# Leftover tokens of a routed block: eight placed token blocks replaced by 32 gathered slots

## What was changed

The places go. The six experts with the most tokens are loaded at once. The first two run on all tokens as before. Every token that chose an expert outside the first two gets a number, its slot, from 1 to 32; products of the normalised tokens with a 0/1 matrix of 32 columns gather these tokens, already turned, and their gates. The other four listed experts run on all 32 slots, each in a strip of 32 rows of the result. The results are summed over the experts, turned, and added through the turned 0/1 matrix into the two banks that hold the shared expert's sums. These banks are therefore read later, after the return. The general loop runs if the slots or the listed experts do not suffice.

```diff
-            for i in range(DENSE):
-                load_expert(i, dense[i])
-            sp.wait_ge(places_ready, 3)
...
-            for j in range(PLACES):
-                load_expert(DENSE + j, placed[j])
+            for i in range(LISTED):
+                load_expert(i, listed[i])
...
+            def gather_picked():
...
+                for b in range(B):
+                    nc.tensor.matmul(pick_bank[:, 0:SLOTS], x2g[:, b, 0:D], slot_hot[:, b, :], start=(b == 0), stop=(b == B - 1))
+                for b in range(B):
+                    r = b % STRIPS
+                    last = nc.tensor.matmul(pick_bank[SLOTS * r:SLOTS * (r + 1), SLOTS:SLOTS + E], slot_hot[:, b, :], x2g[:, b, D:D + E],
+                                            start=(b < STRIPS), stop=(b >= STRIPS), tile_position=(0, SLOTS * r), skip_group_check=True)
+            def turn_slots():
...
+                for i in range(4):
+                    last = nc.tensor.matmul(bank[Y_BANK[1]][0:2 * SLOTS, i * P:(i + 1) * P],
+                                            slot_hot_bf[:, i, :, :].rearrange("p t s -> p (t s)"), ident_bf[:, :], start=True, stop=True)
+            def pick_up():
...
+                nc.tensor.matmul(pick_bank[:, 2 * P:2 * P + 1], pick_spread[:, :, :].rearrange("p r s -> p (r s)"), ones_mat[:, 0:1],
+                                 start=True, stop=True)
...
+                for r in range(STRIPS):
+                    last = nc.tensor.matmul(pick_bank[SLOTS * r:SLOTS * (r + 1), 0:2 * P], pickedT, tile_w[:, DENSE + r, 0:2 * P],
+                                            start=True, stop=True, tile_position=(0, SLOTS * r))
+            def pick_down():
...
+                for r in range(STRIPS):
+                    last = nc.tensor.matmul(pick_bank[:, 0:SLOTS], tile_w[:, DENSE + r, 2 * P:3 * P], pick_hidT[:, SLOTS * r:SLOTS * (r + 1)],
+                                            start=(r == 0), stop=(r == STRIPS - 1))
+            def return_picked():
...
+                for i in range(4):
+                    for t in range(2):
+                        rows = slice(SLOTS * t, SLOTS * (t + 1))
+                        last = nc.tensor.matmul(bank[SUM_BANK[t]][:, i * P:(i + 1) * P], slot_hotT[rows, i, :], pick_y[rows, :],
+                                                start=False, stop=True, tile_position=(SLOTS * t, 0), skip_group_check=True)
```

TensorE's order after the shared chunk 11 (`rank_rows` is one column, `turn_pick_hid` and `turn_pick_y` are one transpose each):

```diff
+            share_up(14)
+            rank_rows()
+            share_down(12)
+            share_up(15)
+            share_down(13)
+            gather_picked()
             dense_up(0, 0)
+            turn_slots()
+            share_down(14)
             dense_up(0, 1)
+            pick_up()
+            share_down(15)
             dense_up(0, 2)
+            turn_pick_hid()
             dense_down(0, 0)
             dense_up(0, 3)
+            pick_down()
...
             dense_down(0, 1)
+            dense_up(1, 0)
+            turn_pick_y()
+            dense_down(0, 2)
+            dense_up(1, 1)
+            dense_down(0, 3)
+            return_picked()
+            dense_up(1, 2)
+            dense_down(1, 0)
+            dense_up(1, 3)
+            dense_down(1, 1)
+            dense_down(1, 2)
+            dense_down(1, 3)
```

VectorE's order from the second dense expert on:

```diff
+            add_first(3)
+            add_summed(0)
+            add_summed(1)
+            share(SECOND + 2)
+            add_second(0)
+            share(SECOND + 3)
+            for g in range(1, G):
                 add_second(g)
```

More of the change, by code:

```diff
@@ L80, in flamingo_block @@
         expert_back = sb("expert_back", [P, E])
-        pair_back = sb("pair_back", [P, B, E])
+        before = sb("before", [P, P], BF16)
+        ident_bf = sb("ident_bf", [P, P], BF16)
+        slot_number = sb("slot_number", [P, SLOTS])
+        slot_ident = sb("slot_ident", [P, SLOTS])
+        over_weight = sb("over_weight", [P, 8])
         kq_sum = sb("kq_sum", [P, 1])
@@ L139, in flamingo_block @@
         dense_gate = sb("dense_gate", [P, DENSE * B])
+        picked = sb("picked", [P, SLOTS + E])
+        pickedT = picked[:, 0:SLOTS]
+        pick_part = sb("pick_part", [P, STRIPS, E])
+        pick_gate = sb("pick_gate", [P, STRIPS])
+        pick_spread = sb("pick_spread", [P, STRIPS, SLOTS])
+        pick_silu = sb("pick_silu", [P, P])
+        pick_hid = sb("pick_hid", [P, P])
+        pick_hidT = sb("pick_hidT", [P, P])
+        pick_yT = sb("pick_yT", [P, 2, SLOTS])
+        pick_y = sb("pick_y", [2 * SLOTS, D])
+        slot_hotT = sb("slot_hotT", [2 * SLOTS, 4, P])
+        unlisted = sb("unlisted", [P, E])
+        late = sb("late", [P, B])
         left = sb("left", [P, B, E])
@@ L156, in flamingo_block @@
         shared_loaded = sem("shared_loaded")
-        w_loaded = [sem(f"w_loaded{i}") for i in range(DENSE + PLACES)]
+        w_loaded = [sem(f"w_loaded{i}") for i in range(LISTED)]
         stored = sem("stored")
@@ L210, in flamingo_block @@
         gates_ready = sem("gates_ready")
+        listed_expert_ready = sem("listed_expert_ready")
+        listed_hot_ready = sem("listed_hot_ready")
         dense_hot_ready = sem("dense_hot_ready")
         dense_part_ready = sem("dense_part_ready")
-        dense_expert_ready = sem("dense_expert_ready")
-        places_ready = sem("places_ready")
         count_ready = sem("count_ready")
+        pick_consts_ready = sem("pick_consts_ready")
+        scored_ready = sem("scored_ready")
+        running_ready = sem("running_ready")
+        rank_done = sem("rank_done")
+        slot_ready = sem("slot_ready")
+        slot_hot_ready = sem("slot_hot_ready")
+        slot_hot_bf_ready = sem("slot_hot_bf_ready")
+        picked_done = sem("picked_done")
+        picked_ready = sem("picked_ready")
+        pick_spread_ready = sem("pick_spread_ready")
+        pick_up_done = sem("pick_up_done")
+        pick_silu_ready = sem("pick_silu_ready")
+        pick_hid_ready = sem("pick_hid_ready")
+        pick_hid_turned = sem("pick_hid_turned")
+        pick_hidT_ready = sem("pick_hidT_ready")
+        pick_yT_done = sem("pick_yT_done")
+        pick_yT_ready = sem("pick_yT_ready")
+        pick_y_turned = sem("pick_y_turned")
+        pick_y_ready = sem("pick_y_ready")
+        slot_hot_turned = sem("slot_hot_turned")
+        slot_hotT_ready = sem("slot_hotT_ready")
+        pick_returned = sem("pick_returned")
         up_done = sem("up_done")
@@ L279, in _ @@
             sp.wait_ge(count_ready, 1)
-            pairs = sp.value_load(pair_count[0:1, 0:1], min_val=0, max_val=B * E)
-            with sp.If(pairs > PLACES):
+            pairs = sp.value_load(pair_count[0:1, 0:1], min_val=0, max_val=OVER_MAX)
+            with sp.If(pairs > SLOTS):
                 for e in range(E):
@@ L352, in _ @@
             pool.tensor_scalar(ebias_half[:, :], ebias, 0.5, None, ALU.add).then_inc(route_consts_ready, 1)
+            pool.affine_select(out=before[:, :], in_=ones_mat[:, :], compare_op=ALU.is_gt, fill=0.0,
+                               base=0, pattern=[[1, P]], channel_multiplier=-1).then_inc(pick_consts_ready, 1)
+            pool.tensor_copy(ident_bf[:, :], ident[:, :]).then_inc(pick_consts_ready, 1)
+            pool.iota(slot_number[:, :], pattern=[[1, SLOTS]], base=1, channel_multiplier=0,
+                      allow_small_or_imprecise_dtypes=True).then_inc(pick_consts_ready, 1)
+            pool.tensor_tensor(slot_ident[:, :], ident[:, 0:SLOTS], ident[:, SLOTS:2 * SLOTS], ALU.add).then_inc(pick_consts_ready, 1)
+            for i in range(2, STRIPS):
+                pool.wait_ge(pick_consts_ready, 2 + i)
+                pool.tensor_tensor(slot_ident[:, :], slot_ident[:, :], ident[:, i * SLOTS:(i + 1) * SLOTS], ALU.add)\
+                    .then_inc(pick_consts_ready, 1)
+            pool.memset(over_weight[:, 0:DENSE], -1.0).then_inc(pick_consts_ready, 1)
+            pool.memset(over_weight[:, DENSE:8], 0.0).then_inc(pick_consts_ready, 1)
+            pool.wait_ge(pick_consts_ready, 4 + STRIPS)
+            pool.memset(over_weight[:, LISTED:LISTED + 1], float(2 * SLOTS)).then_inc(pick_consts_ready, 1)
             inverse_deviation2(1)
@@ L474, in _ @@
             squash(bank[0])
-            for k in range(9, CHUNKS):
+            for k in range(9, SHARED):
+                silu(k)
+            act.wait_ge(picked_done, 1)
+            nc.scalar.copy(picked[:, :], pick_bank[:, 0:SLOTS + E]).then_inc(picked_ready, 1)
+            silu(FIRST)
+            act.wait_ge(slot_hot_turned, 1)
+            nc.scalar.copy(slot_hotT[:, :, :].rearrange("p b s -> p (b s)"), bank[Y_BANK[1]][0:2 * SLOTS, :]).then_inc(slot_hotT_ready, 1)
+            silu(FIRST + 1)
+            act.wait_ge(pick_up_done, 1)
+            nc.scalar.activation(pick_silu[:, :], pick_bank[:, 0:P], ACT.Silu).then_inc(pick_silu_ready, 1)
+            act.wait_ge(pick_hid_turned, 1)
+            nc.scalar.copy(pick_hidT[:, :], pick_bank[:, 0:P]).then_inc(pick_hidT_ready, 1)
+            silu(FIRST + 2)
+            silu(FIRST + 3)
```

(158 more changed lines are left out.)

194 lines of the change are left out of this document (85 added, 109 removed).

## What the kernel has to compute

```python
x = x + tanh(g_xattn) * attention(ctx, layernorm(x))          # 8 x 128 tokens, D = 128
xf = layernorm(x)
scores = sigmoid(xf @ router_w)                               # 16 experts
_, top_idx = top_k(scores + expert_bias, 2)
gates = sum(one_hot(top_idx, 16) * top_scores[..., None], -2)
shared = (silu(xf @ shared_w1) * (xf @ shared_w2)) @ shared_w3
for e in range(16):
    routed += (silu(xf @ w1[e]) * (xf @ w2[e])) @ w3[e] * gates[:, e]
return x + tanh(g_ffn) * (shared + routed)
```

## Baseline

| | |
|---|---|
| median of 3 runs | 61.34 us (61.33 to 61.95) |
| profiled execution, its own time | 61.8 us |
| its span | 59.9 us |
| TensorE matmuls busy | 55.4 us, 92% of the span |
| VectorE busy | 40.6 us, 68% |
| ScalarE busy | 23.9 us, 40% |
| GpSimd busy | 19.3 us, 32% |
| share of TensorE in the chain that ended last | 68% |
| expert weights, each | 192.0 KB, 3.9 us to landing |

### One profiled run, no edit

How to read it: one execution, slowest core, us unless ns; L and a number is a source line. 1 busy time by engine, 2 the same in 40 slices (tenths; PEclk the granted TensorE clock), 3 DMA queues, 4 the chain that set the end, 5 groups by cost and what they waited for, 6 DMA issues and landing times.

```text
span 59.9 us, 1246 instructions
## 1 busy us (share of the span) xinstructions
PE 55.4 (92%) x357; PEld 47.8 (80%) x357; DVE 40.6 (68%) x170; ACT 23.9 (40%) x72; POOL 19.3 (32%) x43
## 2 busy tenths in 40 slices
PE   4997899999999999999999999999999999999900
PEld 1355598877989999996699999999999999899700
DVE  0038979999893979422189889992676756779840
ACT  0522747886899342254542222222333222223100
POOL 4704059998307979960030442000000000000000
PEclk9999999999999999999999999999999999999999
DMA  0699991000000000000000002259697000000354
GB/s 0 155 274 268 349 365 45 0 0 0 0 16 0 0 0 0 0 0 0 5 0 0 0 0 58 82 146 293 151 331 263 0 0 0 16 0 0 88 145 117
DMA packets 5270, 4.75 MB, mean 79 GB/s; under 512 B 400, under 2 KB 5136, under 8 KB 5264
## 3 DMA queue, kind: packets, MB, share of 16 engines
q1 hardware_dynamic: 4688, 4.26, 22.7%
q10 hardware_dynamic: 576, 0.41, 3.0%
HBM read 4.15 MB, written 0.52 MB: 78 GB/s over the span
## 4 chain that ended last, share of the span: by engine, by line
PE 68%; DVE 13%; DMA 9%; SPq 3%; issue 2%; ACT 1%; DVEq 0%
PE bank L837 18%; PE bank L838 17%; PE bank L851 12%; DMA x_sb<-in_x_dram 9%; PE bank L864 4%; PE bank L981 3%; PE bank L991 3%; PE bank L982 3%; DVE xn L517 3%; DVE final L643 2%; DVE stats L501 2%; PE bank L809 2%; SPq L252 2%; SPq L251 2%; PE bank L815 1%
## 5 line engine op out<-in xcount | busy, mean ns | idle before, releaser
L429 ACT ACTIVATE silu_t<-bank 128x256 f32<-128x256 f32 x28 | 10.8, 385 | 23.6 <-PE bank L838 19.7
L615 DVE TENSOR_TENSOR hid<-silu_t,bank 128x256 f32<-128x256 f32 x28 | 11.5, 416 | 7.7 <-ACT silu_t L429 4.2
L851 PEld LDWEIGHTS bank<-shared_sb,hid 128*128 128x128 f32 x64 | 9.4, 191 | 1.1 <-issue 0.4
L851 PE MATMUL bank<-shared_sb,hid 128*128 128x128 f32 x64 | 9.8, 277 | 0.0
L837 PE MATMUL bank<-x2nT,shared_sb 128*128 128x256 f32 x32 | 9.6, 383 | 0.0
L838 PE MATMUL bank<-x2nT,shared_sb 128*128 128x256 f32 x32 | 9.5, 379 | 0.0
L838 PEld LDWEIGHTS bank<-x2nT,shared_sb 128*128 128x128 f32 x32 | 6.1, 190 | 0.8
L501 DVE BATCH_NORM_STATS2 stats<-x_sb 128x6 f32<-128x128 f32 x8 | 1.9, 284 | 4.4 <-DMA x_sb<-in_x_dram 4.4
L864 PE MATMUL bank<-tile_w,hid 128*128 128x128 f32 x32 | 4.8, 278 | 0.1
L837 PEld LDWEIGHTS bank<-x2nT,shared_sb 128*128 128x128 f32 x32 | 4.8, 191 | 0.1
L837 PE MATMUL bank<-x2nT,tile_w 128*128 128x256 f32 x16 | 4.9, 385 | 0.0
(11 more groups left out here) (117 smaller groups left out, 100.8 us busy)
## 6 DMA issues: line engine op xcount, KB each, us to landing
tile_w<-in_routed_w_dram SPq DMA_DIRECT2D x10, 192.0 KB, 3.9
shared_sb<-in_shared_w_dram SPq DMA_DIRECT2D x1, 768.0 KB, 6.7
out_dram<-final SPq DMA_DIRECT2D x3, 128.0 KB, 1.9
x_sb<-in_x_dram SPq DMA_DIRECT2D x2, 128.0 KB, 4.1
ctx_sb<-in_ctx_dram SPq DMA_DIRECT2D x2, 128.0 KB, 4.1
x_sb<-in_x_dram SPq DMA_DIRECT2D x1, 256.0 KB, 5.1
ctx_sb<-in_ctx_dram SPq DMA_DIRECT2D x1, 256.0 KB, 5.4
params<-in_attn_params_dram ACTq DMA_DIRECT2D x1, 201.0 KB, 3.0
```

The source lines that it names most:

```text
L429: nc.scalar.activation(silu_t[:, k % 3, :], bank[UP_BANK[k % 3]][:, 0:256], ACT.Silu).then_inc(silu_ready, 1)
L615: nc.vector.tensor_tensor(hid[:, k % 3, :], silu_t[:, k % 3, :], bank[UP_BANK[k % 3]][:, 256:512], ALU.mult)\
L851: last = nc.tensor.matmul(dst[:, c * P:(c + 1) * P], hid[:, k % 3, i * P:(i + 1) * P], w3s[:, j, :], start=(j == 0 and c == 0), stop=(j == ...
```

## Timing with the edit

Run time went up by 1.4%.

The changed kernel is slower: the ratio of its time to that of the kernel before is 1.0137, with a 95% interval of 1.0088 to 1.0187. It took 62.20 and 62.36 us, against 61.33 to 61.41 us in most runs of the kernel before. Four of the changed kernel's six runs (63.54 to 64.42 us, which puts the median of all six at 63.55 us) and one of six of the kernel before (63.35 us) fell into a slower state that the ratio leaves out, and what sets this state was not shown. The profiled execution took 62.36 us, with a span of 60.5 us against 59.9 us.

A forecast was written before the change was run, and what follows sets the result against it. TensorE was taken to set the time where the change acts. 6.1 us coming in against 5.36 us removed gave plus 0.7 us on 61.34 us, with nothing for the end: 62.0 us, range 60.6 to 63.1.

The forecast's parts named there:

- the gather: Slot path on TensorE: 16 records of 32 moving columns, each still loading 128 weight columns, to cost about 1.7 us.
- What is removed, 5.36 us: Four place chunks leave TensorE, each 0.90 us of up products plus 0.44 us of down records: 5.36 us saved.
- What comes in, 6.1 us: All new slot-path work on TensorE, from gather to return, to cost 6.1 us together.
- the gates, rank and spread columns: Slot path on TensorE: the products for gates, rank and spread columns to cost 0.7 us.
- the turned slot matrix: Slot path on TensorE: turning the 0/1 slot matrix to cost 0.4 us.
- the strips' up products: Slot path on TensorE: up products in four column strips to cost 0.64 us, like the router's eight strip records.
- the down products: Slot path on TensorE: the records of eight down products to cost 0.9 us.
- the return: Slot path on TensorE: adding results back through half-height weights to cost 1.3 us.
- The two transposes: Slot path on TensorE: two full transposes to cost 0.22 us each, taken from 0.44 us for two.
- The chain of small steps: Slot path's steps through ScalarE and VectorE, interleaved with dense chunks of 1.3 us, expected to be mostly hidden.
- The end, "I put nothing on this": Two 512-column sums now just ahead of the last final additions: nothing in the likeliest case, up to 0.6 us in the upper range.
- The strongest other way, 60.3 us: Narrow products' weight loads hide, records cost their moving columns, new work about 4.3 us; faster by over 1% had chance 0.28.

## Looking back

### Why the prediction came out nearly as it stood

The prediction said 62.0 us, slower, from 61.34 us. The kernel took 62.2 to 62.4 us, a ratio of 1.0137 (1.0088 to 1.0187). In the traces the change costs 0.65 us of TensorE's time and 0.44 us at the end, and 0.23 us was gained ahead of it: 0.86 us.

**The main cause.** The change takes about 5.4 us of products out of a TensorE that has no gap and puts 6.1 us in. The largest item is the gather: 16 records with 32 moving columns each take 1.80 us, 0.11 us a record, because every one loads 128 columns of weights. With 128 moving columns instead of 32 they took 1.88 us and the whole time did not move. With the gather cut into strips of 32 weight columns, as many columns in all but loads that overlap, it and the gates' products behind it took 0.82 us instead of 2.05 us, and, with an instruction transfer kept away from the last store by more warm-up instructions at the start, the kernel took 61.0 to 61.2 us in most runs, 0.9942 of the kernel before. So without this one item's full-width loads the change would have been no loss, as far as the new warm-up, which was not tried alone, changes nothing by itself. The Trainium skill, "TensorE: Matmul & The Clock Gate", section "LDWEIGHTS (loading the stationary operand)", says that the time of a load goes with the number of weight columns, columns / 1.2 in ns, which gives an estimate of 107 ns for 128; this case's trace agrees with 0.11 us a record. By the same rule 32 columns are an estimate of 27 ns, and in the strips a record took about 9 ns, so there the measurement decides.

**What is removed, 5.36 us: held.** With the places left out, the kernel before ran the stretch from the expert count to the last addition in 18.48 us instead of 23.91 us, 5.43 us less.

**What comes in, 6.1 us: the sum held, its terms less.** Between starts of groups the gather took 1.80 us (1.7 foretold), the gates, rank and spread columns 0.57 (0.7), the turned slot matrix 0.34 (0.4), the strips' up products 0.57 (0.64), the down products 0.81 (0.9), the return 1.09 (1.3), all near. The two transposes took 0.11 us each and not 0.22: the length of 0.44 us for two had been read as their cost, where the distance to the next start, 0.28 us in that place, should have been; the 0.64 us for the strips was such a length too. These terms make 5.40 us. What filled the sum up to 6.08 us was not foretold: a wide group next to a narrow one takes 0.52 to 0.55 us instead of 0.43 to 0.44 us, seven times, 0.68 us together. Two errors cancelled, which is luck. One of the seven groups took 0.51 us in the kernel before too, so the two traces differ by 0.65 us and not by the 0.72 us between 6.08 and 5.36.

**The chain of small steps, "mostly hidden": held.** TensorE shows no idle time in the slot path. With the path left out, the stretch from the expert count to the second dense expert's second down product took 15.88 us instead of 21.97 us. These 6.09 us are what the path occupied on TensorE, so no waits came on top.

**The end, "I put nothing on this": missed.** It cost 0.44 us between the second dense expert's second down product and the last addition (3.03 us instead of 2.59 us). The reason given for a cost there, the two sums over 512 columns just ahead of the last additions, was not it. What cost was the number of banks: the slot path took the third bank of the down products, so the last down product waited 0.63 us until an addition had freed one of two. With that product in a bank of its own and the two sums where they were, this end took 2.59 us again. The sums matter where VectorE comes late: with the slot path left out, two down products waited 0.64 and 0.16 us, and the end took 3.43 us. Against the 0.44 us stood 0.23 us that the profiled execution was earlier ahead of the slot path, whose cause is open; that this brought the time nearer to the forecast is luck.

**The strongest other way, 60.3 us by narrow records at the price of their moving columns: did not happen.** At that price four times the moving columns would have added 1.3 us to the gather; they added 0.08 us.

### What to carry to other kernels

Price a short matmul with weights of full height and width by the larger of its weight columns and its moving columns. To gain from few moving columns, cut the weights into narrow strips, or make the narrow operand the weights, as the gates' products do (16 records with 32 weight columns in strips took 0.25 us). Take the cost of a group from start to next start, and add what its wide neighbours lose. When a new path borrows a buffer from a rotation, look at the last use of that rotation first, since nothing behind it hides the wait. And when a gain on the limiting engine does not reach the whole time, look at the last store before doubting the gain.

### What the runs showed of the hardware that was not expected

A record of fp32 with 128 weight columns cost 0.10 us with one moving column (the two records of L977 from 44.36 to 44.56 us), 0.11 us with 32 and 0.12 us with 128 moving columns (1.88 us / 16). Sixty-four records with 32 weight columns in four strips of the array cost about 0.01 us each. Weights of 32 rows are cheaper too: the return's 16 records, with 128 weight columns and 128 moving columns, took 1.09 us, 0.07 us each.

An instruction transfer can end a kernel late: 16 KB, 1.19 to 1.29 us in the packet records, ahead of nine of the 144 packets of the last store, the share of one of 16 DMA engines; the store then landed after 3.2 to 3.5 us instead of 1.6 to 1.8 us. It stood there in four variants whose stores are the same (the slot path left out, the places left out, the gather in strips, and that with 48 more instruction records at the start). With the places left out it was the end that moved: the transfer ran at 52.7 us, and at 51.9 us in the kernel before. With the gather in strips and 128 more records it ran at 51.8 us, and the time fell from 62.8 us and more to 61.0 to 61.2 us in most runs. The Trainium skill, "Runtime: NRT & Kernel Launch", section "Instruction fetch mechanics", says that each sequencer fetches its instructions in 16 KiB blocks over a DMA queue of its own, that this is mostly hidden, and that a taken branch to a block outside the window forces a fetch. The 16 KB agree with the transfers of this queue, while a second instruction queue moved 8 KB at a time in the same traces; hidden it was not, as these runs show. Whether the branch at the end of the program caused the transfer or the plain sequence of blocks did was not tried.
